# Preparation for the later stage on VectorE, in eight pieces between the routed experts' products

**Profiler page.** The page is one execution under the profiler, slowest core; times in us unless marked ns, Lnnn a source line. Parts: engine busy times, 40 slices in busy tenths (PEclk is TensorE's granted clock), DMA queues, the critical chain, the costliest instruction groups (busy, mean ns, idle before and its releaser), DMA issues.

```text
span 225.5 us, 4193 instructions; the slowest of 8 cores (220.8 to 225.5 us)
## 1 busy us (share of the span) xinstructions
PE 197.6 (88%) x1506; PEld 145.3 (64%) x1513; DVE 141.9 (63%) x426; ACT 119.3 (53%) x316; POOL 35.1 (16%) x75
## 2 busy tenths in 40 slices
PE   6788888888998993995999998986899999999993
PEld 6444434344444992993424545674599999999993
DVE  1468788889747399342557658767688545744412
ACT  2343877869331331131367868842487554776450
POOL 4404000000112996000300002106101001000000
PEclk9999999999999997699699999998599999999998
DMA  5999999920000000000000000000000000010000
GB/s 124 234 336 327 349 333 323 337 103 3 1 0 0 3 0 1 0 3 0 0 1 3 3 0 4 3 0 0 0 0 3 1 4 0 0 26 0 3 0 23
DMA packets 2922, 14.39 MB, mean 64 GB/s; under 512 B 324, under 2 KB 1622, under 8 KB 2134
## 3 DMA queue, kind: packets, MB, share of 16 engines
q1 hardware_dynamic: 2486, 13.87, 19.6%
q10 hardware_dynamic: 416, 0.26, 0.5%
HBM read 13.86 MB, written 0.26 MB: 63 GB/s over the span
## 4 chain that ended last, share of the span: by engine, by line
PE 44%; ACT 3%; DVE 3%; issue 1%; POOL 0%; DVEq 0%
PE d_bk L1492 13%; PE d_bk L1355 4%; PE d_bk L1474 3%; PE d_bk L1476 3%; PE d_bk L1475 3%; PE d_bk L1345 3%; PE d_bk L1423 3%; PE d_bk L1308 3%; PE d_bk L1406 2%; PE d_bk L1367 1%; PE d_bk L1339 1%; PE d_bk L1435 1%; ACT d_probT L1521 1%; DVE d_probT L1651 1%; ACT d_prob L1514 1%
## 5 line engine op out<-in xcount | busy, mean ns | idle before, releaser
L1580 ACT ACTIVATE d_h<-d_bk,c_w 128x256 f32<-128x256 f32 x64 | 25.1, 475 | 17.7 <-PE d_bk L1476 17.7
L515 PE MATMUL b_f<-b_warm 128*128 128x512 bf16 x131 | 33.7, 379 | 0.3 <-issue 0.2
L1492 PE MATMUL d_bk<-c_w,d_h 128*128 128x128 f32 x256 | 31.1, 275 | 0.0
L1492 PEld LDWEIGHTS d_bk<-c_w,d_h 128*128 128x128 f32 x256 | 30.0, 192 | 0.1
L515 PEld LDWEIGHTS b_f<-b_warm 128*128 128x128 bf16 x136 | 13.1, 99 | 11.8 <-issue 0.3
L1737 DVE SCALAR_TENSOR_TENSOR c_x<-d_bk,d_comb,c_x 128x128 f32<-128x128 f32 x32 | 9.8, 347 | 15.6 <-PE d_bk L1492 15.6
L1474 PE MATMUL d_bk<-d_fT_hi,c_w_hi 128*128 128x256 f32 x64 | 19.5, 304 | 0.0
L1514 ACT ACTIVATE d_prob<-d_bk,d_negtop 128x128 f32<-128x128 f32 x64 | 17.9, 384 | 2.0 <-PE d_bk L1355 1.6
L1475 PE MATMUL d_bk<-d_fT_lo,c_w_hi 128*128 128x256 f32 x64 | 17.9, 279 | 0.0
L1476 PE MATMUL d_bk<-d_fT_hi,c_w_lo 128*128 128x256 f32 x64 | 17.9, 279 | 0.0
L1645 DVE TENSOR_REDUCE d_negtop<-d_bk 128x4 f32<-128x512 f32 x16 | 10.6, 686 | 8.9 <-PE d_bk L1345 8.9
(11 more groups left out here) (278 smaller groups left out, 414.9 us busy)
## 6 DMA issues: line engine op xcount, KB each, us to landing
c_w<-ffn_w SPq DMA_DIRECT2D x2, 2048.0 KB, 20.0
c_gate<-ffn_gate SPq DMA_DIRECT2D x1, 2048.0 KB, 27.9
c_up<-ffn_up SPq DMA_DIRECT2D x1, 2048.0 KB, 33.6
c_down<-ffn_down SPq DMA_DIRECT2D x1, 2048.0 KB, 38.8
c_w<-pack SPq DMA_DIRECT2D x1, 1224.0 KB, 11.3
c_w<-pack SPq DMA_DIRECT2D x1, 594.0 KB, 9.8
c_ctx_t<-ctxT SPq DMA_DIRECT2D x2, 256.0 KB, 6.3
c_ctx_n<-ctx SPq DMA_DIRECT2D x1, 512.0 KB, 8.5
```

What stands on the lines that cost most here:

```text
L515: nc.tensor.matmul(bank_f[:], warm[:, 0:P], warm[:], start=True, stop=True)
L1492: last = nc.tensor.matmul(answer_bank(i, t), h[:, i % 2, m, t * P:(t + 1) * P], chip.w2[:, e * M + m, :], start=(m == 0), stop=(m == M - 1))
L1580: nc.scalar.activation(h[:, i % 2, m, :], pair(bank_h[m // 2])[:, m % 2, :], ACT.Gelu, bias=chip.weight("b1")[:, e * M + m:e * M + m + 1]) ...
```

**Starting point.**

| | us |
|---|---|
| median of 2 runs | 235.15 |
| the two runs | 227.19 and 243.11 |
| profiled execution, device time | 227.19 |
| its span, slowest core (core 2) | 225.5 |
| spans of the 8 cores | 220.8 to 225.5 |
| TensorE busy, core 2 | 197.6 (88%) |
| VectorE busy | 141.9 (63%) |
| ScalarE busy | 119.3 (53%) |
| GpSimd busy | 35.1 (16%) |

**Task.**

```python
x = x + L0_xattn(layernorm(x), ctx, ctx)         # one head, softmax over 128 keys
x = x + L0_attn(layernorm(x))                    # three gated recurrent layers
x = x + L0_ffn(layernorm(x))                     # 8 experts, each picks 16 of 64 tokens
x = x + L1_xattn(ctx, ctx, layernorm(x), mask)   # 16 heads of 8
x = x + L1_attn(layernorm(x))                    # convolution, gates, state space scan
x = x + L1_ffn(layernorm(x))                     # 8 experts, top 2 of 8 weights
```

```python
gating, idx = top_k(softmax(x @ gate_w.T).T, 16)
x_in = x[b, idx]
h = silu(x_in @ w_gate[e].T) * (x_in @ w_up[e].T)      # 16 x 512
out[b, idx] += gating * (h @ w_down[e].T)
```

**Patch.** The functions prepare_heads and prepare_ssm are split into prepare_own, prepare_mask, prepare_taps(c), prepare_biases and prepare_drive. One piece stands ahead of each product: prepare_own ahead of product 0, prepare_mask ahead of 1, prepare_taps(0) and (1) ahead of 2 and 3, prepare_biases ahead of 4, prepare_drive ahead of 5, spread_keys(0) and (1) ahead of 6, spread_keys(2) ahead of 7, and spread_keys(3) behind product 7. The instructions and their order among themselves are the same, and no other engine's program is changed.

```diff
--- before.py
+++ after.py
@@ -1009,30 +1009,39 @@
                 nc.vector.tensor_scalar(chip.kd[:, :, j, :], chip.ctx_t[:].rearrange("p (b k) -> p b k", k=KV),
                                         chip.own4[:, j:j + 1], None, ALU.mult)
 
-            def prepare_heads():
+            C = CH // P
+
+            def prepare_own():
 
                 for g in range(2):
                     half = slice(S * g, S * g + S)
                     nc.vector.tensor_copy(chip.ident_b[half, :, :], chip.ident[half, half].unsqueeze(1).broadcast_to([S, 2, S]))
                 steps.done(nc.vector.tensor_reduce(chip.own4[:], chip.own[:].rearrange("p (r j) -> p j r", j=UP), AX_X, ALU.add))
+
+            def prepare_mask():
+
                 dve.wait_ge(chip.mask_in, 32)
                 steps.done(nc.vector.tensor_scalar(chip.mask_add[:, 0, :], chip.mask_i[:], 0.0, float(-1e20 / np.sqrt(D)),
                                                    ALU.is_equal, ALU.mult))
                 others = chip.mask_add[:, 1:4, :]
                 nc.vector.tensor_copy(others, chip.mask_add[:, 0, :].unsqueeze(1).broadcast_to([P, 3, KV]))
 
-            def prepare_ssm():
-
-                C = CH // P
-                for c in range(C):
-                    k = c * TAPS + TAPS - 1
-                    nc.vector.scalar_tensor_tensor(chip.tap_bias[:, c:c + 1], chip.weight("b_in")[:, c:c + 1],
-                                                   chip.weight("conv_w")[:, k:k + 1], chip.weight("conv_b")[:, c:c + 1], ALU.mult, ALU.add)
-                    nc.vector.tensor_scalar(chip.keep[:, c, :], chip.keep[:, c, :], chip.delta[:, c:c + 1], None, ALU.mult)
+            def prepare_taps(c):
+
+                k = c * TAPS + TAPS - 1
+                nc.vector.scalar_tensor_tensor(chip.tap_bias[:, c:c + 1], chip.weight("b_in")[:, c:c + 1],
+                                               chip.weight("conv_w")[:, k:k + 1], chip.weight("conv_b")[:, c:c + 1], ALU.mult, ALU.add)
+                nc.vector.tensor_scalar(chip.keep[:, c, :], chip.keep[:, c, :], chip.delta[:, c:c + 1], None, ALU.mult)
+
+            def prepare_biases():
+
                 nc.vector.tensor_scalar(chip.half_b[:, 0:C], chip.weight("b_in")[:, C:2 * C], 0.5, None, ALU.mult)
                 nc.vector.tensor_scalar(chip.half_b[:, C:2 * C], chip.weight("b_d"), 0.5, None, ALU.mult)
                 nc.vector.tensor_scalar(chip.twice_bc[:], chip.weight("b_c"), 2.0, None, ALU.mult)
                 nc.vector.tensor_scalar(chip.in_g2[:], chip.weight("in_g"), float((1.0 + LN_EPS) ** -0.5), None, ALU.mult)
+
+            def prepare_drive():
+
                 steps.done(nc.vector.tensor_tensor(ab[:], chip.weight("ssm_A"), chip.weight("ssm_B"), ALU.mult))
                 steps.done(nc.vector.tensor_reduce(coef[:], ab[:].rearrange("p (c n) -> p c n", n=SN), AX_X, ALU.add))
                 for c in range(C):
@@ -1040,17 +1049,27 @@
                     nc.vector.tensor_scalar(w, w, coef[:, c:c + 1], 0.125, ALU.mult, ALU.mult)
 
             for e in range(E0):
-                if e == 2:
-                    prepare_heads()
-                elif e == 3:
-                    prepare_ssm()
-                elif e >= E0 - UP:
-                    spread_keys(e - (E0 - UP))
+                if e == 0:
+                    prepare_own()
+                elif e == 1:
+                    prepare_mask()
+                elif e in (2, 3):
+                    prepare_taps(e - 2)
+                elif e == 4:
+                    prepare_biases()
+                elif e == 5:
+                    prepare_drive()
+                elif e == 6:
+                    spread_keys(0)
+                    spread_keys(1)
+                else:
+                    spread_keys(2)
                 dve.wait_ge(silu_ready, e + 1)
                 dve.wait_ge(gu_ps, 2 * e + 2)
                 if e >= 2:
                     dve.wait_ge(yT_ps, e - 1)
                 nc.vector.tensor_tensor(hidden[:, e % 2, :], silu[:, e % 2, :], bank_y[e % 2][:], ALU.mult).then_inc(hidden_ready, 1)
+            spread_keys(3)
             dve.wait_ge(y_turned, 2)
             nc.vector.tensor_copy(y_rows[:, 4:8, :].rearrange("p b d -> p (b d)"), spread[1][:]).then_inc(y_sd, 1)
             for u in range(HALVES):
```

**Effect.** Faster: a run takes 2.5% less time than it did.

| | before | changed |
|---|---|---|
| median, us | 228.9 (13 runs) | 222.72 (14 runs) |
| lowest | 226.83 | 221.86 |
| profiled execution | 227.19 | 222.96 |
| its span, slowest core | 225.5 | 221.2 |

The ratio of the changed kernel to the kernel before is 0.9753, with a 95% interval of 0.9717 to 0.9788: 2.5% faster. The forecast was 220.7 us and 2.9%.

The account below looks back on a forecast made before the run. TensorE was bound by a late product 3 behind VectorE's preparation: 3.9 us of late start plus 2.6 of half clock, 6.5 us off 227.19, gives 220.7 us (2.9% less); own range 219 to 222.4, wider range 218 to 225.

Parts of the forecast that it names:

- The stall and its cause: Routed expert stage: prepare_ssm ahead of product 3 delays down 3 by 3.9 us, then half clock costs 2.6 us.
- The room: From expert 1 on, a product may start 1.68 us late; with 2.08 us free, a piece may last 3.76 us.
- The pieces: Preparation cut up between VectorE's products in the routed expert stage; each piece was to cost nothing on the path.
- Piece 0: prepare_own, two casts and one reduce, ahead of product 0: ends about 75.3 us, before 75.84, at no cost.
- Pieces 2 and 3: A tap bias and decay rows each, ahead of products 2 and 3: the longer near 1.9 us, room 2.08, no cost.
- Piece 4: Four tiny scalings ahead of product 4: 1.5 to 2.5 us expected, bounds 0.6 and 5.2, nothing on the path.
- GpSimd's part: Its weight splitting holds up tiny VectorE instructions, a tap bias lasting 1.30 us; rhythm carried over unchanged.
- the last of the sum: Whole kernel: 6.5 us gain taken from the profiled execution's 227.19 us gives 220.7 us, 2.9% less.
- The rival of the later falls missing all cores: Later stage: its clock falls miss every core, leaving core 0 slowest, 219.1 us or lower; chance 0.08.
- The port rival: Piece 4's four instructions each caught by GpSimd, 5.2 us; 1.8 us given back, 222.5 us; chance 0.07.
- The clock rival: Routed expert stage: the clock falls without the stall, only 3.9 us won, 223.3 us; chance 0.06.
- The rivals of no gain and of a slower kernel: Stage end set elsewhere or stall moved, 227.2 us, chance 0.04; long clock fall between the stages, 229.5 us, chance 0.03.

Follow-up runs that it names:

- all five kernels: The kernel before, either half of the change alone, and the changed kernel with six or nine extra reductions ahead of product 3; down 3 late by 0.52 to 3.90 us.
- The held kernel: The kernel before, with GpSimd splitting the later expert weights only after product 3; no ratio, stage 28.7 to 29.1 us, state space block to product 3 2.08 us.

**Why the prediction was right, and where it was off.**

**The stall and its cause** were right: no product waits, no wait of line 1071, full clock through the stage, product 7 at 19.95 us after the first gate block where 93.70 - 73.75 = 19.95 had been forecast. The stage's gain of 6.5 us came on core 3 as 33.3 to 26.8, and core 7's 3.9 came as 4.0.

**The room** of 1.68 us of slack held to 0.01: in all five kernels in which down 3 came late, its delay is the product's lateness less 1.68 or 1.69 us.

**The pieces** were free, as forecast, but the terms for 1 to 3 were bounds that lay high. Piece 0 ended 77.54 - 75.97 = 1.57 us after the first gate block began (1.55 forecast), though its two casts took 1.71 us, not the 1.27 carried over. Pieces 2 and 3 took 1.3 and 0.7 us, not up to 1.9: which instructions GpSimd catches depends on when they come, and sizes carried over from the old places hold only as bounds. Piece 4 took 1.7 (85.81 to 87.49), within 1.5 to 2.5.

**GpSimd's part** was told as a side remark ("how long tiny VectorE instructions last"). The held kernel shows it as most of the block: 4.8 of 6.8 us. The change worked all the same, but the block was a stall only because of it.

**The step that failed** is the last of the sum: 227.19 - 6.5. It took one execution's slowest core as the base and held its start and rest fixed. The cores that were slow in it had started at 73.2 to 73.8 us. The changed profile's slowest core is 76.0 + 26.8 + 118.4 = 221.2, where 219.0 had been forecast for core 2, which started at 73.8; the 2.2 us between them are all start. So the missing term is the start's scatter, which the change doesn't touch. Over repeated runs the base was a low one, too. Without the executions above 230 us, nine of each kernel, the medians are 228.81 and 222.45 us, 6.4 apart, and the means 228.2 and 222.4, 5.8 apart; the interval of the ratio spans 4.8 to 6.5 us, with the stage's 6.5 at its edge. The forecast's own range of 219 to 222.4 had a late start at its upper end and priced it at 1.5 us (220.7 + 1.5 is 222.2); it was 2.2. The median of 222.72 lies just outside that narrower range and inside the one of 218 to 225, which had been widened for the rivals and for such starts.

**The rival of the later falls missing all cores** did not come: cores 1, 3 and 6 have them. **The port rival** fell with piece 4 at 1.7 us. **The clock rival** (a fall without a stall) fell with the clock of 1.0 in the stage. The rivals of no gain and of a slower kernel fell with the ratio.

**What to carry to other kernels.**

Work put on an engine ahead of a step that others wait for is free up to the room between when the step can start and when its result is wanted; read that room off the timeline, cut the work to it, and check that neighbours on a shared path don't stretch it. An instruction of 0.2 us can take 1.3 beside a busy GpSimd, so move it or GpSimd's work to where nobody waits, and mind that holding GpSimd back can make it the last to finish. For a kernel whose time is the slowest of eight cores, subtract a gain from several executions and allow for the spread of the cores' starts.

**What the runs showed of the hardware that was not expected.**

A wait of TensorE costs in steps: 1.00 us cost 1.3 us of the stage, 2.25 us cost 2.5 or 4.1, and 3.72 us cost 4.0 or 6.5 to 6.9, as the granted clock fell to 0.5 (1.2 GHz) behind it or not. Which of the two happens differs between cores that run the same code in the same execution. The same holds of the falls in the later stage: the fall that followed three waits of 0.6 to 1.1 us near 147 to 151 us was worth 2 us on some cores. With ten matmuls of no use in these waits and four at the end of the first stage it was gone from all six cores read, for 0.7 us of both stages together.
